# A Mamba and expert block on one core: the state copies and the halo copy on ScalarE, and every piece of the loop at a new step

## The chip, the cores and the metric

The kernel runs on one core of a Trainium2 chip. The metric is the device time of the program in microseconds (us); less is better. The kernel before has a median of 2373.8 us over 3 runs (2372.17 to 2380.85).

## What is computed

The block takes x (4 sequences of 1024 tokens, 256 wide), normalises it, and adds to x a bidirectional Mamba and a mixture of experts, both on the normalised input. Cut to what matters:

```python
def _mamba(x, in_w, conv_w, conv_b, xproj_w, dt_w, dt_b, A_log, Dp, out_w):
    xi, z = jnp.split(x @ in_w, 2, axis=-1)                   # E = 512 each
    xi = silu(causal depthwise conv of xi, 4 taps, + conv_b)
    dt, Bm, Cm = jnp.split(xi @ xproj_w, [16, 32], axis=-1)   # N = 16 states
    delta = jax.nn.softplus(dt @ dt_w + dt_b)
    def step(h, inp):                                         # over the tokens
        h = jnp.exp(d_t[..., None] * A) * h + (d_t * u_t)[..., None] * b_t[:, None, :]
        y = jnp.einsum('ben,bn->be', h, c_t)
    y = (ys + xi * Dp) * jax.nn.silu(z)
    return y @ out_w

xn = layernorm(x)
mamba = _mamba(xn, forward weights) + flip(_mamba(flip(xn), backward weights))
ffn   = top-2 of 8 experts, at most 1280 rows each, silu(g) * u, then w3, scattered back by weight
out   = x + mamba + ffn
```

All arithmetic is float32.

## The kernel before

Each sequence and direction is done in two units of 512 tokens: forward first half, forward second half, backward second half, backward first half. That makes 4 x 4 = 16 units, numbered by batch b and unit uu. The scan of a unit goes by state n (16 of them) and by group e of 128 channels (4 of them). An **iteration** covers 4 states, so 16 **steps** s = 4n + e; a unit has 4 iterations (q), the program 64 of them (g). Even units begin their scans with 0, odd units with the states that the unit before left in the tile `state`.

At each step the engines do a fixed core of work:

- ScalarE (ACT) makes the decay, exp(A * delta), 128x512, in `decay` (L1030), into one of two banks `ps_a`; at one step of an iteration (`third`) into the bank `ps_x` instead. `decay` of step s waits until scan s-2 has left the bank, save at the third step.
- GpSimd (POOL) makes delta*u*B for two steps at a time, 128x1024, in `product` (L718), into one of two tiles `bm`; product j serves steps 2j and 2j+1 and waits for scan 2j-3.
- VectorE (DVE) runs the scan of the step (L1718), which writes h, and then `add_state` (L1731), which multiplies a turned state of four steps earlier by c and adds it to y.
- TensorE (PE) turns h by four 128x128 transposes (`turn_states`, L1389) into one of two banks `ps_hT`. The turn at steps 0, 4, 8 and 12 waits for the scan of the step before; every turn waits for the add of two steps before, which frees the bank.

All other work is hung on steps in between: the prologue for the next unit (input projection `xi`, convolution, `proj`, `v`, softplus and `delta`, `c`, `y`), the epilogue of the unit before (`z`, gate, turn, output projection) and one block of 160 expert rows (`slots`, four pairs of gate and up products, `down`, `rows`, with gather and scatter DMAs by POOL). Each engine executes its own instruction stream in order, and the streams meet by semaphores. The order of each stream is written out by hand: four tables, `PE_AT`, `ACT_AT`, `DVE_AT` and `POOL_AT`, give the step of each piece. The function `due` looks up whether a piece stands at step s; a number of 16 or more means the next iteration's step less 16, a negative one the iteration before. Within a step each engine does its core work first and then the pieces in the order of the code.

```python
def due(step, s, before, now, after):
    return (before, now, after)[1 - step // STEPS] if step % STEPS == s else None
...
if j == 0 and before:
    save(before, NPI - 1)
if j in (3, 5, 7) and now:
    save(now, (j - 3) // 2)
```

The chain that the text below calls the **delta chain**: PE `v_in` (L1217) fills `ps_q`; ACT does `softplus_abs`, `softplus_exp`, `softplus_log` (L855, L860, L864); DVE adds them up in `delta` (L1618); `z_in` of PE (L1245) then waits for `delta`, since it writes the same bank `ps_q`. After it ACT does `tanh_z` (L878), and DVE `silu_z` (L1625).

The two functions that move: `save` copies the last column of h of four channel groups, 128x4, into `state` (POOL, L675, four times an iteration), and DVE's scan of a state two later waits for it before it overwrites h. `move_halo` copies three columns of `xi`, 128x12, from the tail to the head once the convolution has read it (POOL, L613, once an iteration).

Other lines that are spoken of: `tanh_g` L907 and `half_g` L913 (ACT, from the bank `ps_m` that the gate product filled), `times_up` L1645 (DVE, after gate and up), `times_gate` L639 (POOL, called "hidden" in the table), `tanh_conv` L832 (ACT, after the convolution), `make_u2` L1611 (DVE), the convolution's matmuls L1196, `gate_or_up` L1303, `down` L1316, `out_proj` L1273 (then ACT's L892), `ybr_out` L927, scatter L693, gather L683.

## Time and profile before

| what | value |
|---|---|
| median of 3 runs | 2373.8 us |
| the profiled execution, its own time | 2376.66 us |
| its span | 2375.0 us |
| busy, share of the span | PE 93%, DVE 91%, POOL 87%, ACT 69% |
| mean granted clock of TensorE | 0.973 of full speed |

The first 200 us or so normalise x, route the tokens and prepare the first unit; the 64 iterations fill nearly all the rest. In the trace one iteration is found by the instruction that stands in it once, for example DVE's `delta`. Rows of the timeline give start, duration, engine, line, operation and, in square brackets, how long the engine was idle before it and what ended that. Neighbouring instructions of one engine overlap at their ends, so what one costs its engine is read as the distance from its start to the next one's start.

### The profile page before, as it was taken

The numbers are of one execution on the slowest core, as the hardware profiler recorded it, in microseconds if no ns is written. First come the engines' busy times: TensorE is split into PE (matmuls) and PEld (weight loads), VectorE is DVE, ScalarE is ACT, GpSimd is POOL, SyncE is SP. The second block draws the span as 40 slices with busy tenths as digits, with TensorE's granted clock in tenths as the row PEclk, the third lists the DMA queues.
The fourth block names the chain that finished last, engine by engine and source line by source line (L and its number), as shares of the span: only waits on it lengthen the run. The fifth ranks groups of instructions, "written<-read, shape, count | busy, mean of one in ns | idle before, by whom it ended". The sixth has DMA issues, their size and how long they took to land.

```text
span 2375.0 us, 59103 instructions
## 1 busy us (share of the span) xinstructions
PE 2205.7 (93%) x16144; PEld 2028.5 (85%) x16144; DVE 2152.5 (91%) x2862; ACT 1641.5 (69%) x3169; POOL 2058.7 (87%) x1672
## 2 busy tenths in 40 slices
PE   6658899999999999999999999999999999999887
PEld 5558889889988998889888988988898898889776
DVE  7329999999999999999998999999999999999996
ACT  6546777777777777777776777777777777777553
POOL 0758899999999999989898998999999999999985
PEclk8659999999999999999999999999999999999999
DMA  5551212323222232223222222222223222211311
GB/s 191 104 192 60 81 46 52 90 54 79 69 65 65 48 96 52 65 72 85 70 48 71 51 79 72 65 77 60 72 54 89 52 78 72 65 42 36 90 40 20
DMA packets 117366, 170.44 MB, mean 72 GB/s; under 512 B 29171, under 2 KB 104819, under 8 KB 108853
## 3 DMA queue, kind: packets, MB, share of 16 engines
q1 hardware_dynamic: 87412, 138.01, 18.0%
q0 software_dynamic: 29696, 29.45, 9.0%
q8 instruction: 108, 1.77, 0.3%
q14 instruction: 150, 1.22, 0.2%
HBM read 137.56 MB, written 34.03 MB: 72 GB/s over the span
## 4 chain that ended last, share of the span: by engine, by line
PE 51%; DVE 16%; issue 15%; POOL 9%; ACT 6%; DMA 1%; DVEq 1%; ACTq 1%; POOLq 0%; SPq 0%
PE ps_m L1303 12%; PE ps_hT L1389 11%; DVE hy L1718 9%; PE ps_m L1316 9%; PE ps_x L1196 6%; POOL bm L718 6%; DVE hy L1731 4%; PE ps_q L1273 4%; PE ps_x L1206 2%; PE ps_q L1232 2%; DVE tg L1645 1%; POOL out L693 1%; PE ps_q L1265 1%; ACT ps_a L1030 1%; ACT th L864 1%
## 5 line engine op out<-in xcount | busy, mean ns | idle before, releaser
L1731 DVE SCALAR_TENSOR_TENSOR hy<-ps_hT,c_t,hy 128x512 f32<-128x512 f32 x1024 | 744.4, 727 | 48.4 <-PE ps_hT L1389 47.2
L718 POOL TENSOR_TENSOR bm<-duT,big 128x1024 f32<-128x1024 f32 x256 | 666.6, 2605 | 8.6 <-DVE hy L1718 5.2
L718 POOL TENSOR_TENSOR bm<-big 128x1024 f32<-128x1024 f32 x256 | 663.9, 2594 | 6.8 <-DVE hy L1718 3.4
L1389 PE MATMUL ps_hT<-cst,hy 128*128 128x128 f32 x4096 | 630.3, 277 | 38.9 <-DVE hy L1718 35.3
L1303 PE MATMUL ps_m<-xbT,wmoe 128*128 128x160 f32 x4096 | 624.9, 301 | 10.3 <-ACT gs L913 6.1
L1718 DVE TENSOR_TENSOR_SCAN hy<-ps_a,state,bm 128x512 f32<-128x512 f32 x480 | 611.3, 1274 | 4.5 <-ACT ps_a L1030 2.5
L1718 DVE TENSOR_TENSOR_SCAN hy<-ps_a,bm 128x512 f32<-128x512 f32 x480 | 581.8, 1213 | 28.2 <-POOL bm L718 18.2
L1303 PEld LDWEIGHTS ps_m<-xbT,wmoe 128*128 128x128 f32 x4096 | 573.6, 191 | 17.5 <-issue 13.0
L1389 PEld LDWEIGHTS ps_hT<-cst,hy 128*128 128x128 f32 x4096 | 479.8, 142 | 115.2 <-issue 78.2
L1030 ACT ACTIVATE ps_a<-big,negA 128x512 f32<-128x512 f32 x480 | 327.6, 691 | 94.8 <-DVE hy L1718 92.5
L1030 ACT ACTIVATE ps_a<-dT,negA 128x512 f32<-128x512 f32 x480 | 327.1, 691 | 63.3 <-DVE hy L1718 57.1
L1316 PE MATMUL ps_m<-hm,wmoe 128*128 128x160 f32 x2048 | 300.3, 299 | 1.9 <-POOL hm L639 1.9
L639 POOL TENSOR_TENSOR hm<-tg,gs 128x320 f32<-128x320 f32 x256 | 285.5, 1115 | 16.0 <-DVE tg L1645 8.3
L1316 PEld LDWEIGHTS ps_m<-hm,wmoe 128*128 128x128 f32 x2048 | 282.1, 190 | 2.7 <-POOL hm L639 2.6
L693 POOL DMA_INDIRECT out<-ybr,to_row x128 | 190.6, 1489 | 75.6 <-issue 68.2
L1196 PE MATMUL ps_x<-xi,taps 128*128 128x128 f32 x1536 | 200.9, 283 | 12.5 <-ACT ps_x L824 12.5
L1196 PEld LDWEIGHTS ps_x<-xi,taps 128*128 128x128 f32 x1536 | 191.0, 199 | 13.8 <-ACT ps_x L824 10.5
L907 ACT ACTIVATE tg<-ps_m 128x320 f32<-128x320 f32 x256 | 113.1, 442 | 104.3 <-PE ps_m L1303 103.0
L675 POOL COPY state<-hy 128x4 f32<-128x4 f32 (+1 forms) x256 | 108.6, 424 | 76.5 <-DVE hy L1718 76.5
L683 POOL DMA_INDIRECT xbr<-xf_d,from_row x128 | 123.1, 962 | 49.5 <-issue 37.1
L832 ACT ACTIVATE th<-ps_x 128x512 f32<-128x512 f32 x64 | 38.2, 597 | 183.1 <-PE ps_x L1196 183.1
L1245 PE MATMUL ps_q<-in_w,xnE 128*128 128x512 f32 x240 | 117.0, 610 | 28.7 <-issue 28.7
(158 smaller groups left out, 2962.2 us busy)
## 6 DMA issues: line engine op xcount, KB each, us to landing
big<-bT_d SPq DMA_DIRECT2D x64, 1024.0 KB, 5.0
wmoe<-in_w12T SPq DMA_DIRECT2D x64, 256.0 KB, 3.5
wmoe<-in_w3T SPq DMA_DIRECT2D x64, 128.0 KB, 3.4
xnP<-xnT_d SPq DMA_DIRECT2D x64, 128.0 KB, 4.5
xnE<-xnT_d SPq DMA_DIRECT2D x60, 128.0 KB, 2.1
out<-ygT POOLq DMA_DIRECT2D x60, 128.0 KB, 3.2
taps<-taps_d SPq DMA_DIRECT2D x8, 768.0 KB, 4.4
big<-in_x SPq DMA_DIRECT2D x8, 512.0 KB, 5.5
```

Source lines behind the costliest of these rows:

```text
L639: eng.tensor_tensor(hm[:, 2 * i:2 * i + 2, :].rearrange("p f c -> p (f c)"), tu[i % 2][:], gs[i % 2][:], ALU.mult).then_inc(hm_done, 1)
L683: eng.indirect_dma_start(xbr[:, j, :], None, xf_d, bass.IndirectOffsetOnAxis(ap=from_row[:, j, 0:1], axis=0)).then_inc(xb_in, 16)
L693: eng.indirect_dma_start(out, bass.IndirectOffsetOnAxis(ap=to_row[:, j, 0:1], axis=0), ybr[:, j * D:(j + 1) * D], None, bounds_check=TOKEN ...
L718: eng.tensor_tensor(bm[j % 2][:], duT[it.uu % 2][:, 2 * half:2 * half + 2, :], bbc[:, bass.ds(it.q % 2, 1), n, :].broadcast_to([P, 2, H]), ...
L1030: eng.activation((ps_x if third else ps_a[s % 2])[:, :], dT[it.uu % 2][:, e, :], ACT.Exp, scale=negA[DIR[it.uu]][:, bass.ds(it.q * NPI + n ...
L1196: ins = eng.matmul(ps_x[:, e * P:(e + 1) * P], taps[:, e * HALO + k, :], xi[:, e, off:off + P], start=False, stop=(k == HALO - 1), skip_gr ...
L1245: ins = eng.matmul(ps_q[:, :], xnE[:, k, :], in_w[d][:, k, E:2 * E], start=(k == 0), stop=(k == KD - 1))
L1303: ins = eng.matmul(ps_m[up][:, f * CH:(f + 1) * CH], w12[w][:, k, c0:c0 + P], xbT[:, k, :], start=(k == 0), stop=(k == KD - 1))
L1316: ins = eng.matmul(ps_m[0][:, k * CH:(k + 1) * CH], w3[w][:, f, k * P:(k + 1) * P], hm[:, f, :], start=(f == 0), stop=(f == FB - 1))
L1389: ins = eng.transpose(ps_hT[tt % 2][:, e * P:(e + 1) * P], h[n % 2][:, e, tt * P:(tt + 1) * P], ident)
L1718: eng.tensor_tensor_scan(h[n % 2][:, e, flip], ex_of(s)[:, flip], bm[s // 2 % 2][:, e % 2, flip], init, ALU.mult, ALU.add)\
L1731: eng.scalar_tensor_tensor(out=y[par][:, tt, :], in0=ps_hT[tt % 2][:, :], scalar=c_t[par][:, tt, bass.ds(it.q * NPI + n, 1)], in1=y[par][: ...
```

## The change

`save` and `move_halo` are taken out of GpSimd's stream and put into ScalarE's, as ACTIVATE instructions with the function Copy. The saves stand at ACT steps 6, 10, 13 and 17 (the next iteration's 1), the halo copy at step 1. The clearing of the halo at the start of a direction stays on GpSimd. All four tables get new numbers. No other function is touched.

```diff
-PE_AT = dict(zlast=3, xi=-6, conv=(-1, 0), proj=3, v=6, c=5, y=17, z=8, turn=13, out=(15, 15), slots=1,
-             gate=(7, 9, 12, 14), up=(7, 11, 14, 15), down=(18, 18, 20, 20), rows=22)
-ACT_AT = dict(zlast=4, xi=-5, conv=(-3, 0), tanh=1, proj=5, c=6, abs=7, softplus=7, log=8, y=20, z=9, turn=13,
-              out=16, slots=5, gate=(9, 10, 13, 15), half=(9, 10, 13, 15), down=22, rows=23, third=9, logset=3)
-DVE_AT = dict(zlast=5, u2=2, delta=7, z=9, up=(8, 12, 14, 16))
-POOL_AT = dict(halo=3, du=(5, 7), gated=6, hidden=(5, 7, 8, 9), gather=-6, accum=9, scatter=12)
+PE_AT = dict(zlast=3, xi=-6, conv=(-1, 0), proj=3, v=6, c=4, y=17, z=9, turn=13, out=(14, 15), slots=0,
+             gate=(7, 10, 11, 12), up=(7, 11, 13, 14), down=(19, 19, 20, 20), rows=22)
+ACT_AT = dict(halo=1, save=(6, 10, 13, 17), zlast=4, xi=-5, conv=(-4, -1), tanh=1, proj=5, c=6, abs=7,
+              softplus=7, log=8, y=19, z=9, turn=14, out=15, slots=3, gate=(9, 11, 12, 15),
+              half=(9, 10, 12, 16), down=22, rows=23, third=8, logset=3)
+DVE_AT = dict(zlast=5, u2=1, delta=7, z=9, up=(8, 11, 13, 15))
+POOL_AT = dict(halo=3, du=(5, 6), gated=6, hidden=(5, 7, 7, 9), gather=-6, accum=9, scatter=12)
...
-                eng.tensor_copy(dst, src).then_inc(halo, 1)
...
-                eng.tensor_copy(state[:, bass.ds(it.q * NPI + n, 1), :],
-                                h[n % 2][:, :, col:col + 1].rearrange("p e a -> p a e")).then_inc(saved, 1)
...
+                eng.activation(state[:, bass.ds(it.q * NPI + n, 1), :].rearrange("p a e -> p (a e)"),
+                               h[n % 2][:, :, col:col + 1].rearrange("p e a -> p (e a)"), ACT.Copy).then_inc(saved, 1)
...
+                eng.activation(dst, src, ACT.Copy).then_inc(halo, 1)
...
+                    for n, step in enumerate(ACT_AT["save"]):
+                        it = due(step, *near)
+                        if it:
+                            save(it, n)
...
+                    it = due(ACT_AT["halo"], *near)
+                    if it and it.pro:
+                        move_halo(DIR[(it.uu + 1) % UNITS], it.g + TT)
```

The order of the instructions moves as follows. PE, steps 6 to 11 of an iteration, from the dt projection on (`dtb` is its input, `xnE` that of `z_in`), before:

```order
L1217 MATMUL ps_q<-dtb,dt_w 128x128 x4
L1389 MATMUL ps_hT<-cst,hy 128x128 x4
L1303 MATMUL ps_m<-xbT,wmoe 128x160 x8
L1389 MATMUL ps_hT<-cst,hy 128x128 x4
L1245 MATMUL ps_q<-in_w,xnE 128x512 x2
L1389 MATMUL ps_hT<-cst,hy 128x128 x4
L1303 MATMUL ps_m<-xbT,wmoe 128x160 x4
L1389 MATMUL ps_hT<-cst,hy 128x128 x4
L1177 MATMUL ps_x<-xnP,in_w 128x128 x8
L1389 MATMUL ps_hT<-cst,hy 128x128 x4
L1303 MATMUL ps_m<-xbT,wmoe 128x160 x4
```

The same place in the changed kernel, where all lines below L600 have other numbers (L1391 is the turn, L1247 `z_in`, L1305 gate and up):

```order
L1219 MATMUL ps_q<-dtb,dt_w 128x128 x4
L1391 MATMUL ps_hT<-cst,hy 128x128 x4
L1305 MATMUL ps_m<-xbT,wmoe 128x160 x8
L1391 MATMUL ps_hT<-cst,hy 128x128 x8
L1247 MATMUL ps_q<-in_w,xnE 128x512 x2
L1391 MATMUL ps_hT<-cst,hy 128x128 x4
L1305 MATMUL ps_m<-xbT,wmoe 128x160 x4
L1179 MATMUL ps_x<-xnP,in_w 128x128 x8
L1391 MATMUL ps_hT<-cst,hy 128x128 x4
L1305 MATMUL ps_m<-xbT,wmoe 128x160 x8
```

`z_in` now has two turns ahead of it (x8) instead of one, and the second gate product has moved from step 9 to 10, its neighbour from 12 to 11.

POOL, from product 5 of an iteration to product 1 of the next (`hm` is `times_gate`, `duT` is `make_du`, `sz` is `gate_y`), before:

```order
L718 TENSOR_TENSOR bm<-big 128x1024
L675 COPY state<-hy 128x4
L639 TENSOR_TENSOR hm<-tg,gs 128x320
L622 TENSOR_TENSOR duT<-dT,u 128x2x128
L718 TENSOR_TENSOR bm<-big 128x1024
L630 TENSOR_TENSOR sz<-hy,sz 128x512
L718 TENSOR_TENSOR bm<-big 128x1024
L675 COPY state<-hy 128x4
L639 TENSOR_TENSOR hm<-tg,gs 128x320
L622 TENSOR_TENSOR duT<-dT,u 128x2x128
L718 TENSOR_TENSOR bm<-big 128x1024
L675 COPY state<-hy 128x4
```

and in the changed kernel (L705 is the product, L633 `times_gate`):

```order
L705 TENSOR_TENSOR bm<-big 128x1024
L633 TENSOR_TENSOR hm<-tg,gs 128x320
L616 TENSOR_TENSOR duT<-dT,u 128x2x128
L705 TENSOR_TENSOR bm<-big 128x1024
L616 TENSOR_TENSOR duT<-dT,u 128x2x128
L624 TENSOR_TENSOR sz<-hy,sz 128x512
L705 TENSOR_TENSOR bm<-big 128x1024
L633 TENSOR_TENSOR hm<-tg,gs 128x320 x2
L705 TENSOR_TENSOR bm<-big 128x1024 x2
```

The copies are gone, the two products at the turn of the iteration stand side by side, and the third `times_gate` now stands ahead of the first of them.

ACT, steps 15 to 3, in the changed kernel (L1025 is the decay, L873 the output of `out_proj`, L1007 `save`, L1015 `move_halo`, L813 `tanh_conv`):

```order
L1025 ACTIVATE ps_a<-big,negA 128x512
L888 ACTIVATE tg<-ps_m 128x320
L805 ACTIVATE ps_x<-ps_x,cv_b,cv_w 128x128 x2
L873 ACTIVATE ygT<-ps_q 128x256
L1025 ACTIVATE ps_a<-big,negA 128x512
L894 ACTIVATE gs<-ps_m 128x320
L1025 ACTIVATE ps_a<-big,negA 128x512
L1007 ACTIVATE state<-hy 128x4
L1015 ACTIVATE xi<-xi 128x4x3
L813 ACTIVATE th<-ps_x 128x512
```

Before, L892 (now L873) and the pair L824 (now L805) both stood one decay later, and neither copy was there.

## Rows read from the trace of the kernel before

**Rows 1.** The page, part 1, and the windows view of 280 us in steady state.

```profile
PE 2205.7 (93%) x16144; PEld 2028.5 (85%) x16144; DVE 2152.5 (91%) x2862; ACT 1641.5 (69%) x3169; POOL 2058.7 (87%) x1672
...
1320.00:1600.00 280.00, 272.88 (x2042) 252.07 (x2041) 267.36 (x322) 204.68 (x398) 255.73 (x207) 1.00 0.26 70
```

**Rows 2.** One source line, whole run: DVE's delta, L1618 (duration min/median/max, first and last start).

```profile
L1618 DVE SCALAR_TENSOR_TENSOR big<-ps_q,th x32: 680/692/693, 180.9 to 2198.7; 128x512 f32<-128x512 f32 x18, 128x512 f32 x14
```

**Rows 3.** Timeline of PE, one iteration from z_in to z_in.

```profile
1310.92 1.96 PE L1245 MATMUL ps_q<-in_w,xnE 128*128 128x512 f32 x4 [0.55 <-issue]
...
1314.67 1.95 PE L1177 MATMUL ps_x<-xnP,in_w 128*128 128x128 f32 x16
...
1316.90 1.25 PE L1303 MATMUL ps_m<-xbT,wmoe 128*128 128x160 f32 x8
1318.39 0.65 PE L1389 MATMUL ps_hT<-cst,hy 128*128 128x128 f32 x4 [0.24 <-DVE hy L1718]
1318.88 1.25 PE L1303 MATMUL ps_m<-xbT,wmoe 128*128 128x160 f32 x8
1319.96 0.60 PE L1389 MATMUL ps_hT<-cst,hy 128*128 128x128 f32 x4
1320.40 0.60 PE L1265 MATMUL ps_q<-cst,sz 128*128 128x128 f32 x4
...
1340.06 1.15 PE L1217 MATMUL ps_q<-dtb,dt_w 17*128 17x128 f32 x8
1341.14 0.66 PE L1389 MATMUL ps_hT<-cst,hy 128*128 128x128 f32 x4
1341.63 2.34 PE L1303 MATMUL ps_m<-xbT,wmoe 128*128 128x160 f32 x16
1343.81 0.60 PE L1389 MATMUL ps_hT<-cst,hy 128*128 128x128 f32 x4
1344.96 1.52 PE L1245 MATMUL ps_q<-in_w,xnE 128*128 128x512 f32 x3 [0.55 <-issue]
```

**Rows 4.** Timeline of DVE, the same iteration: two adds of state, and delta.

```profile
1322.13 0.72 DVE L1731 SCALAR_TENSOR_TENSOR hy<-ps_hT,c_t,hy 128x512 f32<-128x512 f32 x1
...
1328.95 0.75 DVE L1731 SCALAR_TENSOR_TENSOR hy<-ps_hT,c_t,hy 128x512 f32<-128x512 f32 x1 [0.80 <-PE ps_hT L1389]
...
1344.16 0.69 DVE L1618 SCALAR_TENSOR_TENSOR big<-ps_q,th 128x512 f32 x1 [0.79 <-ACT th L864]
```

**Rows 5.** Timeline of ACT, the same iteration.

```profile
1330.29 0.60 ACT L832 ACTIVATE th<-ps_x 128x512 f32<-128x512 f32 x1 [3.01 <-PE ps_x L1196]
...
1332.14 1.28 ACT L1078 ACT_TABLE_LOAD   x1
1333.44 0.69 ACT L1030 ACTIVATE ps_a<-dT,negA 128x512 f32<-128x512 f32 x1
...
1341.41 0.60 ACT L855 ACTIVATE th<-ps_q 128x512 f32<-128x512 f32 x1
```

**Rows 6.** Groups by line and form, whole run: the copies, and the nearest ACT instructions.

```profile
L675 POOL COPY state<-hy 128x4 f32<-128x4 f32 x144 | 59.9, 416 | 38.7 <-DVE hy L1718 38.7
L848 ACT ACTIVATE c_t<-ps_x 128x16 f32<-128x16 f32 x38 | 6.9, 182 | 9.6 <-PE ps_x L1223 9.1
L613 POOL COPY xi<-xi 128x12 f32<-128x12 f32 x60 | 11.7, 195 | 0.0
```

**Rows 7.** Timeline of POOL, the same iteration, around the save of the last state.

```profile
1326.68 0.19 POOL L675 COPY state<-hy 128x4 f32 x1 [1.11 <-DVE hy L1718]
...
1327.82 2.37 POOL L718 TENSOR_TENSOR bm<-duT,big 128x1024 f32<-128x1024 f32 x1
```

**Rows 8.** Lines and waits, whole run: DVE's scan (L1718) and its waits.

```profile
L1718 DVE TENSOR_TENSOR_SCAN hy<-ps_a,state,bm 128x512 f32<-128x512 f32 x480 | 611.3, 1274 | 4.5 <-ACT ps_a L1030 2.5
L1718 DVE TENSOR_TENSOR_SCAN hy<-ps_a,bm 128x512 f32<-128x512 f32 x480 | 581.8, 1213 | 28.2 <-POOL bm L718 18.2
...
DVE hy L1718 <- POOL bm L718: 18.2, 5, 15.0
```

More of the change, by code:

```diff
@@ L606, in zero_halo @@
                 eng.memset(xi[:, :, 0:HALO] if d == 0 else xi[:, :, P:P + HALO], 0.0).then_inc(halo0, 1)
-            def move_halo(d, ps):
-                held(tap, ps + 1)
-                tail, head = xi[:, :, P:P + HALO], xi[:, :, 0:HALO]
-                src, dst = (tail, head) if d == 0 else (head, tail)
-                eng.tensor_copy(dst, src).then_inc(halo, 1)
             def make_du(uu, q, ps, i):
@@ L669, in _ @@
             make_taps(1, taps1)
-            def save(it, n):
-                held(scan_done, it.g * 16 + (4 * n + 4 + SCAN0))
-                col = H - 1 if DIR[it.uu] == 0 else 0
-                eng.tensor_copy(state[:, bass.ds(it.q * NPI + n, 1), :],
-                                h[n % 2][:, :, col:col + 1].rearrange("p e a -> p a e")).then_inc(saved, 1)
             def gather_rows(g):
@@ L727, in iteration @@
                         product(now, j)
-                    if j == 0 and before:
-                        save(before, NPI - 1)
-                    if j in (3, 5, 7) and now:
-                        save(now, (j - 3) // 2)
                     near = [2 * j, before, now, after]
@@ L747, in iteration @@
                     if it and it.pro:
-                        d = DIR[(it.uu + 1) % UNITS]
-                        move_halo(d, it.g + TT)
                         if it.uu % 2 == 0 and isinstance(it.q, int) and it.q == TT - 1:
@@ L1020, in _, with save, move_halo @@
             eng.wait_ge(taps_out, 32)
+            def save(it, n):
+                held(scan_done, it.g * 16 + (4 * n + 4 + SCAN0))
+                col = H - 1 if DIR[it.uu] == 0 else 0
+                eng.activation(state[:, bass.ds(it.q * NPI + n, 1), :].rearrange("p a e -> p (a e)"),
+                               h[n % 2][:, :, col:col + 1].rearrange("p e a -> p (e a)"), ACT.Copy).then_inc(saved, 1)
+            def move_halo(d, ps):
+                held(tap, ps + 1)
+                tail, head = xi[:, :, P:P + HALO], xi[:, :, 0:HALO]
+                src, dst = (tail, head) if d == 0 else (head, tail)
+                eng.activation(dst, src, ACT.Copy).then_inc(halo, 1)
             def decay(it, s, third):
```

## The prediction

> **What bounds the kernel now.** I read the page's first part and the windows view first: in 280 us of steady state TensorE is busy for 272.88, VectorE for 267.36, GpSimd for 255.73, ScalarE for 204.68, and the granted clock is 1.00, the 2.4 GHz level [rows 1]. TensorE sets the pace, VectorE is close behind, and no engine can be sped up by taking a little work from GpSimd unless somebody waits for GpSimd. Next the length of an iteration. The `delta` of units with odd number writes `big`; the first belongs to iteration 0, the last to iteration 59, and they start at 180.9 and 2198.7 us [rows 2]: 2017.8 / 59 = 34.20 us per iteration. Sixty of the 64 iterations carry the full load of pieces, epilogue included, so **0.1 us per iteration is 6 us, or 0.25%**.
>
> Then the timelines of one iteration, to see where TensorE loses time. There are two places.
>
> - Before `z_in`. The turn at step 8 starts at 1343.81 and costs 0.44 (a turn's distance to its neighbour, 1319.96 to 1320.40), so `z_in` could start at 1344.25; it starts at 1344.96 [rows 3]. Lost: **0.71**. The profile calls it "issue", but `delta` on VectorE starts at 1344.16 and lasts 0.69, to 1344.85 [rows 4], and `z_in` waits for it. `delta` in turn waited 0.79 for ScalarE's logarithm, which is the end of the delta chain: dt projection over at 1341.14 [rows 3], first softplus step at 1341.41 [rows 5], `delta` at 1344.16.
> - Before the turn at step 12. The up product before it starts at 1316.90 and costs 1.08 (1318.88 to 1319.96); the turn could start at 1317.98 and starts at 1318.39, waiting for VectorE's scan [rows 3]. Lost: **0.41**.
>
> Together 1.12 of the 34.04 us from `z_in` to `z_in`. The other 32.9 are matmuls. VectorE loses as well: 0.79 ahead of `delta`, and 0.80 ahead of an add at 1328.95 whose turn came late [rows 4], since step 15 of TensorE holds out projection, an up product and half the convolution. GpSimd holds nobody up: VectorE's scans waited for its product five times in the whole run, 18.2 us, of which 15.0 at once [rows 8].
>
> **The change, part by part.** *The copies leave GpSimd.* Four saves and a halo copy, 0.42 us and 0.195 us by the groups [rows 6], and the wait of 1.11 us that the last save makes for scan 15 [rows 7]. That is 4 x 0.42 + 0.2 + 1.1 = 3.0 us at most. Since nobody waits for GpSimd, I cost this at **nothing**. It is cover for the rest: GpSimd is busy for 31.2 us of an iteration [rows 1] and waits 1.1 for that scan, and what remains, an estimated 1.8, is mostly the issue of its DMAs. With the copies left there, a faster loop would run into GpSimd after 1 us.
>
> *The copies arrive on ScalarE.* No row shows such an ACTIVATE with SBUF on both sides. The nearest row is the 128x16 copy into `c_t`, 0.182 us; the far bound is the same copy as GpSimd's record has it, 0.42 [rows 6]. I take 0.2, by the nearer row: 5 x 0.2 = 1.0 us per iteration, between 0.9 and 2.1. ScalarE is idle for 75.3 of 280 us, 9.2 per iteration [rows 1]. Where they stand: save 0, 1 and 2 at steps 6, 10, 13 come after decays that waited for a later scan than they need, so they add no wait. Save 3 falls into the wait for the convolution, 3.01 us now [rows 5]. Only the halo copy stands on a path: it goes between the convolution's end and `tanh_conv`, whose result `make_u2` needs, and `make_u2` moves a step (1.77 us) ahead. In the old timing VectorE comes to that place at 1331.8 (the add at 1328.95 [rows 4], then 0.67 for it, 0.40 for `times_up`, 1.13 for the scan, 0.64 for the next add); `tanh_conv` is over at 1330.89 [rows 5], or 1331.1 with the halo copy. Room 0.7, cost **nothing**; with 0.42 for the copy still nothing. The Trainium skill, "ScalarE: Activation LUTs", section "What ACT_TABLE_LOAD costs", gives an ACTIVATE with immediate operands as 186 ns plus 0.833 ns per element. By it the four saves and the halo copy would be an estimated 0.95 us per iteration; the 128x16 row is a little below that rule.
>
> *`z_in` from step 8 to 9.* TensorE does one more turn, 0.44 us, while `delta` is on its way; that turn needs only the add of step 7, which is ahead of `delta` on VectorE. The loss of 0.71 becomes 0.27. Gain **0.44**. What hangs behind: `tanh_z` and `silu_z` start off `z_in`, which starts at the same distance behind `delta` as before.
>
> *The second gate product from step 9 to 10, an up product beside the third gate from step 12 and 14 to 11 to 13.* Between `z_in` and the turn of step 12 TensorE now has two gate products, one up product, `xi` and turns 10 and 11: 1.79 + 0.44 + 1.08 + 1.79 + 0.44 + 2 x 1.08 = 7.7 (1.79 is the 1.95 of `z_in` and `xi` less the overlap of 0.16 [rows 3]), so this turn stands 7.9 us behind `delta`. Scan 11 ends 7.5 us behind it in an even unit: four scans of 1.13 and three adds of 0.64 (the durations [rows 8, 4] less an overlap of 0.08), 0.39 for `times_up`, 0.60 for `silu_z`. In an odd unit, whose scans take 1.274 instead of 1.213 us [rows 8], it is 7.8. The wait of 0.41 is gone. Gain **0.41**.
>
> *Step 15 of TensorE gets lighter* (an up product and half of the out projection go to 14), so VectorE's wait of 0.80 mostly goes. VectorE isn't the bound; gain nothing, but the slack goes back into its lead.
>
> *New waits.* Up product 3 now stands at step 14 and needs VectorE's `times_up` of step 13. By the same counting TensorE is there at 12.7 us behind `delta` and `times_up` is done at 12.7 in even units, 12.9 in odd. Bounds: 0 and 0.5, if VectorE is half an up product later; I take 0 and 0.2, and 0.1 more in odd units for the turn of step 3. Mean **-0.15**. On ScalarE the out projection's copy stands before decay 16 instead of behind it, which puts scan 0 behind TensorE's out projection: decay ready at about 16.5, VectorE there at 16.4, cost nothing while the delta wait (0.79) absorbs it. On GpSimd two `times_gate` stand ahead of product 0 and wait for step 13's `times_up`: from there 0.8 + 2.4 us to the product's end, while VectorE needs 0.4 + 4 x 0.9 + 0.3 to scan 0. Cost nothing, with 0.2 to spare in the mean; this is where GpSimd's freed time is spent. DMA queues: the order on SP's and GpSimd's is as before, and the loads have most of an iteration of room.
>
> **Sum.** 0.44 + 0.41 - 0.15 = 0.70 us per iteration; 60 times that is 42 us. The first four iterations have no epilogue and gain a little less, the start (200 us) and the end don't change: I take **42 us**. The profiled execution took 2376.66 us, 0.12% above the median, with a span of 2375.0; 2376.7 - 42 = 2334.7, and against the median 2373.8 - 42 = 2332. Bounds: all 1.12 us gone is 67 us (2307); a new wait of 0.5 in every iteration instead of 0.15 is 21 us (2353).
>
> **Rivals.**
>
> *1. More than that (chance 0.14, about 2305).* The waits at `z_in` go wholly because the delta chain itself gets shorter, and no new one comes. For it: everything that feeds it is moved by little. Against: the chain from dt projection to `delta` is the same five instructions.
>
> *2. Step 3 of ScalarE is too full (chance 0.15, about 2365).* Between decays 3 and 4 it now has the two `xbT` copies, `y` and the table load; before, `xbT` stood at step 5 and `y` behind the next decay. Table load to next decay costs 1.30 us (1332.14 to 1333.44) [rows 5], so decay 4 is over some 24.1 us behind `delta`, with VectorE there at 24.2. Should it come 1.3 us later, VectorE's idle 0.8 ahead of `delta` absorbs most, 0.5 us stays and the net gain is 0.15 us per iteration, 9 us. The row speaks against it: the instruction behind the load starts at once. The same page and section of the Trainium skill counts a drain of about 1.38 us beside the load of 1.283 for every switch, which would be this case; the trace shows the 1.283 and no drain.
>
> *3. Slower (chance 0.09, about 2400).* VectorE becomes the bound, by `times_up` at step 13. Its up product stands behind the turn of step 13 and the gate's turn: 0.44 + 0.44 + 1.08 + 0.26 for the way = 2.2 us from the start of that turn, and 0.64 of it VectorE spends in the add. As long as TensorE leads there (turn at 1319.96, add at 1322.13: 2.17 now [rows 3, 4]) nothing waits. If the lead falls to under 0.5 us, VectorE waits up to 1.3 us an iteration, and GpSimd's product 0, queued behind it, adds 0.4. VectorE is busy 32.6 us an iteration [rows 1], and with a delta wait of 0.3 that makes 34.6, 0.45 more than now: +27 us. It decides at a lead of 1.6 us at step 13; I expect 2.0.
>
> *4. The copies don't leave GpSimd, or come back as something dearer.* The order of the instructions excludes the first; a table reload for Copy would be the second, but Copy stands among tanh, exp and logarithm now, with two loads an iteration. No chance worth counting.
>
> **How the numbers follow.** Forecast (2312 to 2353): 0.62. Rival 1: 0.14, rival 2: 0.15, rival 3: 0.09. A measurement of this kernel can tell 0.5% from no change, so the bound of faster is 2362. A third of rival 2 lies below it: faster 0.81, same 0.10, slower 0.09. The range reaches from 2303 (rival 1) to 2368 (rival 2) and leaves out rival 3 and the ends. One stall of 6 us that any run may have at a loop's edge lies within it.
>
> **What would show it.** Right: iterations of 33.4 to 33.6 us between deltas; the gap before `z_in` about 0.3; no wait before the turn of step 12; TensorE busy for over 274 of 280 us; ScalarE's five copies at 0.2 us each, its busy share up by 3 points; GpSimd with waits of over 1 us ahead of the third `times_gate`. Wrong: waits of VectorE for a decay at step 4 (rival 2) or for `times_up` and product 0 (rival 3), or a wait of TensorE of over 0.4 us for `times_up` before the last up product.

## The result, and the profile after

The changed kernel takes 2365.4 us (median of 7 runs, 2359.5 to 2367.0) against 2376.5 for the kernel before (median of 7 runs on the same chip; the first three of them gave the 2373.8 known so far): a ratio of 0.9948, interval 0.9933 to 0.9963. It is faster, by **11 us**, where 42 were forecast; 2365.4 lies within the range of 2303 to 2368, near its upper end. The profiled execution took 2365.93 us with a span of 2363.9.

First the page's first part (busy time of each engine) and the windows view (the same for one stretch of time) of the changed kernel, as in [rows 1].

```profile
PE 2223.5 (94%) x16144; PEld 2026.2 (86%) x16144; DVE 2151.5 (91%) x2862; ACT 1684.8 (71%) x3485; POOL 2014.1 (85%) x1356
...
1320.00:1600.00 280.00, 276.68 (x2071) 252.81 (x2070) 269.67 (x324) 212.11 (x439) 253.50 (x168) 1.00 0.27 70
```

In steady state TensorE is busy for 276.7 of 280 us instead of 272.9. ScalarE has gained 7 us and GpSimd lost 2. Now the row that answers to [rows 2], `delta`, which is L1620 here:

```profile
L1620 DVE SCALAR_TENSOR_TENSOR big<-ps_q,th x32: 691/692/693, 187.3 to 2180.9; 128x512 f32<-128x512 f32 x18, 128x512 f32 x14
```

This one row splits the run in three. The 59 iterations between its ends take 1993.6 us instead of 2017.8: 33.79 each instead of 34.20. What lies ahead of the first has grown from 180.9 to 187.3, and what follows the last, up to the end of the span, from 176.3 to 183.0.

| | before | after | difference |
|---|---|---|---|
| start, to the first of these `delta` | 180.9 | 187.3 | +6.4 |
| 59 iterations | 2017.8 | 1993.6 | -24.2 |
| from the last to the end | 176.3 | 183.0 | +6.7 |
| span | 2375.0 | 2363.9 | -11.1 |

So three things went another way than forecast: the loop gave 0.41 us per iteration instead of 0.70, and both ends lost, where nothing was expected. Of what the forecast named as signs, TensorE's busy time, the two waits and the price of the copies came as it said, and none of its signs of being wrong showed; but the iterations are longer than the 33.4 to 33.6 us that it gave.

The two places in the loop, in an even unit (timeline of TensorE, after):

```profile
1337.73 1.04 PE L1391 MATMUL ps_hT<-cst,hy 128*128 128x128 f32 x8
1338.89 1.96 PE L1247 MATMUL ps_q<-in_w,xnE 128*128 128x512 f32 x4
...
1344.43 2.34 PE L1305 MATMUL ps_m<-xbT,wmoe 128*128 128x160 f32 x16
1346.60 0.60 PE L1391 MATMUL ps_hT<-cst,hy 128*128 128x128 f32 x4
1347.04 1.25 PE L1305 MATMUL ps_m<-xbT,wmoe 128*128 128x160 f32 x8
```

Two turns cost 0.87; from 1337.73 to `z_in` are 1.16, so it loses 0.29, where the kernel before lost 0.71 and the forecast was 0.27. Two gate products and an up product later the turn of step 12 follows its neighbour after 2.17, the plain cost of 16 such matmuls: the wait of 0.41 is gone. Over all full iterations the two losses were 0.69 and 0.42 us in even units before, 0.67 and 0.63 in odd ones, and are 0.30 and 0.01, 0.24 and 0.00 now. Read at these two places the change has done all that it was meant to do. Next, the stretch from one iteration to the next, in an odd unit: TensorE's, VectorE's and ScalarE's timelines, after.

```profile
1451.40 1.03 PE L1275 MATMUL ps_q<-out_w,ygT 128*128 128x256 f32 x4
1452.54 1.33 PE L1305 MATMUL ps_m<-xbT,wmoe 128*128 128x160 f32 x8
...
1454.14 1.03 PE L1275 MATMUL ps_q<-out_w,ygT 128*128 128x256 f32 x4
...
1459.77 0.60 PE L1391 MATMUL ps_hT<-cst,hy 128*128 128x128 f32 x4
1460.85 0.66 PE L1391 MATMUL ps_hT<-cst,hy 128*128 128x128 f32 x4 [0.48 <-DVE hy L1733]
1461.34 2.34 PE L1318 MATMUL ps_m<-hm,wmoe 128*128 128x160 f32 x16
```

```profile
1457.03 1.28 DVE L1720 TENSOR_TENSOR_SCAN hy<-ps_a,state,bm 128x512 f32<-128x512 f32 x1 [0.57 <-PE ps_hT L1391]
...
1460.07 0.73 DVE L1733 SCALAR_TENSOR_TENSOR hy<-ps_hT,c_t,hy 128x512 f32<-128x512 f32 x1
```

```profile
1455.29 0.38 ACT L873 ACTIVATE ygT<-ps_q 128x256 f32<-128x256 f32 x1 [2.01 <-PE ps_q L1275]
1455.89 0.69 ACT L1025 ACTIVATE ps_a<-big,negA 128x512 f32<-128x512 f32 x1 [0.22 <-issue]
```

ScalarE waits 2.01 us for the second half of the out projection (over at 1455.17), copies it, and only then makes decay 16, the decay of the next iteration's scan 0, over at 1456.58. Scan 0 on VectorE starts at 1457.03, after 0.57 of idleness, and everything behind it on VectorE comes as much later. The add of step 1 is over at 1460.80, and the turn of step 3 on TensorE, which waits for it, starts at 1460.85, 0.6 late. This is one of the longer waits of scan 0: from one iteration to the next it lies between 0 and 0.72 us, 0.32 on average in even and 0.30 in odd units.

### The profile page after: what moved, and what is told of

Read it like the earlier page. It is cut to its first block, busy times and chain, and to the rows that moved or that the text cites. A ratio compares the mean times of both kernels' runs of the same rounds, so it can differ in the third digit from the quotient of the medians.

```text
span 2363.9 us, 59165 instructions
## 1 busy us (share of the span) xinstructions
PE 2223.5 (94%) x16144; PEld 2026.2 (86%) x16144; DVE 2151.5 (91%) x2862; ACT 1684.8 (71%) x3485; POOL 2014.1 (85%) x1356
## 4 chain that ended last, share of the span: by engine, by line
PE 82%; DVE 6%; issue 5%; ACT 3%; POOL 2%; DMA 1%; DVEq 0%; ACTq 0%; SPq 0%; POOLq 0%
PE ps_m L1305 20%; PE ps_hT L1391 18%; PE ps_m L1318 12%; PE ps_x L1198 7%; PE ps_q L1247 4%; PE ps_x L1179 4%; PE ps_q L1275 4%; DVE hy L1720 3%; PE ps_x L1208 3%; PE ps_q L1219 3%; DVE hy L1733 2%; PE ps_q L1234 2%; POOL bm L705 1%; PE ps_q L1267 1%; PE ps_m L1330 1%
## 5 line engine op out<-in xcount | busy, mean ns | idle before, releaser
L705 POOL TENSOR_TENSOR bm<-big 128x1024 f32<-128x1024 f32 x256 | 652.5, 2555 | 37.4 <-DVE hy L1720 36.4
L705 POOL TENSOR_TENSOR bm<-duT,big 128x1024 f32<-128x1024 f32 x256 | 651.2, 2551 | 27.2 <-DVE hy L1720 19.7
L1391 PE MATMUL ps_hT<-cst,hy 128*128 128x128 f32 x4096 | 610.7, 278 | 32.1 <-DVE hy L1733 24.1
L1305 PE MATMUL ps_m<-xbT,wmoe 128*128 128x160 f32 x4096 | 627.7, 301 | 12.9 <-DVE tg L1647 5.3
L1305 PEld LDWEIGHTS ps_m<-xbT,wmoe 128*128 128x128 f32 x4096 | 570.6, 191 | 34.4 <-issue 32.1
L1391 PEld LDWEIGHTS ps_hT<-cst,hy 128*128 128x128 f32 x4096 | 469.2, 142 | 113.5 <-DVE hy L1733 76.5
L1025 ACT ACTIVATE ps_a<-big,negA 128x512 f32<-128x512 f32 x480 | 328.7, 689 | 87.8 <-DVE hy L1720 82.8
L1025 ACT ACTIVATE ps_a<-dT,negA 128x512 f32<-128x512 f32 x480 | 327.1, 689 | 60.3 <-DVE hy L1720 53.4
L633 POOL TENSOR_TENSOR hm<-tg,gs 128x320 f32<-128x320 f32 x256 | 300.7, 1178 | 65.1 <-DVE tg L1647 65.1
L1318 PEld LDWEIGHTS ps_m<-hm,wmoe 128*128 128x128 f32 x2048 | 287.4, 193 | 0.1
L1647 DVE SCALAR_TENSOR_TENSOR tg<-tg,ps_m 128x320 f32<-128x320 f32 x256 | 123.5, 482 | 3.5 <-PE ps_m L1305 3.3
L894 ACT ACTIVATE gs<-ps_m 128x320 f32<-128x320 f32 x256 | 110.3, 431 | 21.2 <-PE ps_m L1305 20.1
L1275 PE MATMUL ps_q<-out_w,ygT 128*128 128x256 f32 x480 | 123.5, 380 | 0.0
```

Of the source, the lines that this page charges most:

```text
L633: eng.tensor_tensor(hm[:, 2 * i:2 * i + 2, :].rearrange("p f c -> p (f c)"), tu[i % 2][:], gs[i % 2][:], ALU.mult).then_inc(hm_done, 1)
L705: eng.tensor_tensor(bm[j % 2][:], duT[it.uu % 2][:, 2 * half:2 * half + 2, :], bbc[:, bass.ds(it.q % 2, 1), n, :].broadcast_to([P, 2, H]), ...
L1025: eng.activation((ps_x if third else ps_a[s % 2])[:, :], dT[it.uu % 2][:, e, :], ACT.Exp, scale=negA[DIR[it.uu]][:, bass.ds(it.q * NPI + n ...
L1275: ins = eng.matmul(ps_q[:, 0:D], ygT[:, e * P:(e + 1) * P], out_w[d][:, e, :], start=(e == 0), stop=(e == ET - 1))
L1305: ins = eng.matmul(ps_m[up][:, f * CH:(f + 1) * CH], w12[w][:, k, c0:c0 + P], xbT[:, k, :], start=(k == 0), stop=(k == KD - 1))
L1318: ins = eng.matmul(ps_m[0][:, k * CH:(k + 1) * CH], w3[w][:, f, k * P:(k + 1) * P], hm[:, f, :], start=(f == 0), stop=(f == FB - 1))
```

## Experiments

Most change one entry of a table, in the changed kernel or in the one before. Medians are of 4 to 12 runs each and come with the ratio to the kernel before, on the same chip. The chips differ: the kernel before took 2376.5 us beside the changed kernel, 2380.2 beside the first four experiments (`down`, `out`, the two with the copies), 2378.7 beside `slots` at 1, all three together, `z_in` at 9 and the late up product, and 2378.9 beside the other three. So across groups the ratios are to be compared, not the microseconds. "Even/odd" is the mean iteration between deltas in even and odd units, without the first four and one long one at a loop's edge: 34.08/34.25 before, 33.55/33.88 after.

**Down at 18.** `-down=(19, 19, 20, 20)` `+down=(18, 18, 20, 20)` in `PE_AT`: a down product again stands between the turns of steps 2 and 3.

> The changed kernel with the first two down products back at step 2 (18 in the table) instead of 3. Theory A: the moved down products left two turns side by side on TensorE, and the second waits for VectorE's add (0.15 us an iteration in even units, 0.4 in odd), and the gap lets the clock fall in the last unit. Then this run loses that wait: 12 to 18 us in the loop and up to 6 at the end, 2342 to 2353 us, ratio 0.985 to 0.990 to the kernel before. Theory B: VectorE is the bound in odd units, whatever TensorE does; then the wait only moves, 2362 to 2368, ratio 0.994 to 0.997.

Measured: 2348.3 us, 0.9871 (0.9850 to 0.9892), 0.8% below the changed kernel. The loop takes 1986.5 us, 7 less (33.40/33.79); the end 174.3, 8.7 less. The time is that of theory A, by luck in part: the loop gave less than the 12 to 18 us that it was to give, and the end more than 6. In the loop the wait moves one turn on, as this row of its TensorE timeline shows in an odd unit:

```profile
1461.09 0.65 PE L1391 MATMUL ps_hT<-cst,hy 128*128 128x128 f32 x4 [0.55 <-DVE hy L1720]
```

The turn of step 4 now waits for scan 3, which is theory B's mechanism. The cover for step 3 is no cure for a VectorE that is late.

**Out projection's copy at 16.** `-out=15` `+out=16` in `ACT_AT`: decay 16 again ahead of the copy.

> The changed kernel with ScalarE's copy of the out projection back behind the decay of scan 0 (step 16 instead of 15). Theory A2: this copy, which waits 2.0 us for TensorE, holds back the decay and so scan 0 by 0.3 us (even) to 0.6 us (odd), and this lateness returns as TensorE's wait at the turn of step 3. Then the wait of scan 0 is gone and the iteration is 0.1 to 0.3 us shorter: 2347 to 2359 us, ratio 0.988 to 0.993. Theory B (VectorE has slack ahead of delta that absorbs it, as the prediction put it): 2362 to 2368 us, ratio 0.994 to 0.997.

Measured: 2346.5 us, 0.9859 (0.9837 to 0.9881), a little more than theory A2 gave. The loop takes 1978.8 us, 15 less (33.33/33.53); the end is 181.5, 1.5 less. The same stretch of an odd unit, in ScalarE's, VectorE's and TensorE's timelines of this kernel:

```profile
1444.04 0.69 ACT L1025 ACTIVATE ps_a<-big,negA 128x512 f32<-128x512 f32 x1 [0.53 <-DVE hy L1720]
...
1445.53 0.38 ACT L873 ACTIVATE ygT<-ps_q 128x256 f32<-128x256 f32 x1 [0.44 <-PE ps_q L1275]
```

```profile
1446.61 1.27 DVE L1720 TENSOR_TENSOR_SCAN hy<-ps_a,state,bm 128x512 f32<-128x512 f32 x1
```

```profile
1450.00 1.07 PE L1391 MATMUL ps_hT<-cst,hy 128*128 128x128 f32 x8
1450.91 2.34 PE L1318 MATMUL ps_m<-hm,wmoe 128*128 128x160 f32 x16
```

The decay is ready before the copy's wait begins. Scan 0 waits for nothing, and the turns of steps 2 and 3 stand together and cost 0.91, where they cost 1.57 in the changed kernel. TensorE's timeline up to the turn of step 15 is the same in both kernels to 0.02 us, counted from `delta`; so that turn, which the profile names as what ended VectorE's 0.57, was not its cause. A wait for several semaphores is put down to the last of them; here the decay, over at 1456.58, was late too, and without its lateness there is no wait.

The sum over the loop agrees. From the start of the turn of step 2 to what follows the turn of step 3 TensorE takes, without the four and the one iteration left out above, 1.10 us in even and 1.25 in odd units in the changed kernel (0.87 to 1.36, and 0.87 to 1.71), and 0.87 and 0.91 in this one: 0.23 and 0.34 less, which is all of the 0.22 and 0.35 us that the iterations are shorter. Scan 0 waits 0.02 us at most in any of them.

**Copies on GpSimd, with the new tables.** `save` and `move_halo` go back into GpSimd's stream, and come out of ScalarE's.

> The changed kernel's tables, with the saves and the halo copy on GpSimd as before. As the prediction put it, GpSimd's relief is only cover: GpSimd waits 0.7 to 1.0 us an iteration now, the copies cost 0.15 to 0.3 us each, so the loop runs into GpSimd by at most 0.3 us an iteration: 2365 to 2383 us, ratio 0.994 to 1.003. If the move is what brings the gain: 2376 us or more, ratio 1.000 or more. If the copies on ScalarE cost something: below 2360, ratio under 0.993.

Measured: 2361.2 us, 0.9925 (0.9908 to 0.9943), iterations 33.53/33.87 as after (33.55/33.88). The ratio is at the edge of what was expected if the copies cost ScalarE something, but its interval and that of the changed kernel (0.9933 to 0.9963) overlap, and the iterations do not show it.

**Only the copies moved.** The kernel before with its own tables, `save` and `move_halo` on ScalarE at the steps that the change gives them.

> The kernel before, its tables unchanged, with the saves at ScalarE's steps 6, 10, 13 and 17 and the halo copy at 1. The prediction costs both sides at nothing: 2372 to 2381 us, ratio 0.998 to 1.002. If GpSimd's relief is worth something by itself: 2365 or less, ratio under 0.996. If ScalarE's copies delay decays: 2385 or more, ratio over 1.004.

Measured: 2376.2 us, 0.9993 (0.9981 to 1.0005); iterations 34.07/34.26. By these two the move of the copies is worth nothing that the iterations show, in either direction.

**The slots' transposes at step 1.** `-slots=0` `+slots=1` in `PE_AT`.

> The changed kernel with the expert rows' transposes (slots) back at TensorE's step 1 instead of 0. In the first iteration they wait 7.5 us for the first gather, and the second half of the convolution stands behind them. Theory: the 5 us that the start lost come from this alone: 2357 to 2362 us, ratio 0.991 to 0.994, the first delta of the loop at 181 to 183 us instead of 187, iterations unchanged. Rival: the start was lost by make_u2's earlier step or by chance: 2364 to 2367, ratio 0.994 to 0.996, first delta at 186 to 188.

Measured: 2358.6 us, 0.9912 (0.9888 to 0.9937), the loop as after (33.55/33.88). The first `delta` comes at 185.7 us instead of 187.3, later than the 181 to 183 expected. In the changed kernel's TensorE timeline the start looks like this, and below it VectorE's (its first scan of the loop, and `make_u2`):

```profile
170.38 0.80 PE L1287 MATMUL ps_m<-cst,xbr 80*128 80x80 f32 x4 [7.49 <-DMA xbr<-xf_d,from_row]
170.97 2.85 PE L1198 MATMUL ps_x<-xi,taps 128*128 128x128 f32 x12
```

```profile
162.52 2.34 DVE L1720 TENSOR_TENSOR_SCAN hy<-ps_a,bm 128x512 f32<-128x512 f32 x2 [14.19 <-POOL bm L705]
...
174.76 0.69 DVE L1613 SCALAR_TENSOR_TENSOR u<-th,ps_x 128x512 f32<-128x512 f32 x1 [9.90 <-ACT th L813]
```

TensorE waits 7.49 us for the first gather of expert rows, and the second half of the convolution, on which VectorE's `make_u2` depends through `tanh_conv`, stands behind that wait; in the kernel before it stood ahead of it. VectorE waits 9.90 us there. Over all kernels of this study this wait is 9.4 to 10.4 us with `slots` at 0 (4 kernels) and 0 to 2.8 with 1 (9 kernels, before and those below included), and from the first scan to the first `delta` are 24.2 to 25.2 us with 0 (24.7 on average) and 18.3 to 20.0 with 1 (19.1). So the gather costs the start about 5.5 us. That this run's `delta` came only 1.6 us earlier is because its first scan began at 166.5 instead of 162.5; this beginning lies between 161.5 and 166.5 from kernel to kernel, and why is not shown. The rest of what this run gained lies in its end, 179.8 instead of 183.0; it is taken up below.

**All three together.** `down=(18, 18, 20, 20)`, `slots=1` and ScalarE's `out=16` in the changed kernel.

> The changed kernel with all three put back: down products at 18, the out projection's copy at 16, slots at 1. If the three causes are apart (turn of step 3, decay of scan 0, start), even units take 33.2 to 33.35 us an iteration and odd ones 33.4 to 33.5, the end is 9 us shorter and the start 5: 2330 to 2339 us, ratio 0.979 to 0.984. If the first two are one and the same wait: 2341 to 2346, ratio 0.984 to 0.987.

Measured: **2330.8 us, 0.9798 (0.9773 to 0.9824)**. It beats both kernels; by the ratios it is 1.5% below the changed kernel. The windows view and `delta`:

```profile
1320.00:1600.00 280.00, 278.16 (x2083) 255.04 (x2081) 272.24 (x327) 215.52 (x444) 255.62 (x169) 1.00 0.26 67
```

```profile
L1620 DVE SCALAR_TENSOR_TENSOR big<-ps_q,th x32: 691/692/693, 183.6 to 2159.9; 128x512 f32<-128x512 f32 x18, 128x512 f32 x14
```

That is 1976.3 / 59 = 33.50 us per iteration, TensorE busy for 278.2 of 280 us, and an end of 172.1 us. The time is what was expected of three causes apart, but in the loop the first two are one: with the copy at 16 the iterations take 33.33/33.53, and `down` at 18 beside it leaves them at 33.32/33.49. What `down` adds lies in the end.

**What `z_in` at 9 is worth alone.** The kernel before with `-z=8` `+z=9` in `PE_AT`, nothing else.

> The kernel before with one number changed, z_in at step 9 instead of 8. Theory (the prediction's term): the wait before z_in falls from 0.71 to 0.27, 0.44 us an iteration, 26 us: 2345 to 2355 us, ratio 0.987 to 0.991. Rival: without the other moves the gained time comes back as a longer wait before the turn of step 12, which waits for VectorE's scan: 2370 to 2378 us, ratio 0.996 to 1.000.

Measured: 2379.8 us, 1.0002 (0.9987 to 1.0017), iterations 34.08/34.25: **nothing**. Its TensorE timeline in an even unit, at the same two places:

```profile
1314.67 1.04 PE L1389 MATMUL ps_hT<-cst,hy 128*128 128x128 f32 x8
1315.82 1.96 PE L1245 MATMUL ps_q<-in_w,xnE 128*128 128x512 f32 x4
...
1321.40 1.25 PE L1303 MATMUL ps_m<-xbT,wmoe 128*128 128x160 f32 x8
1323.30 0.65 PE L1389 MATMUL ps_hT<-cst,hy 128*128 128x128 f32 x4 [0.64 <-DVE hy L1718]
```

The wait before `z_in` is down to 0.28 as forecast, but the turn of step 12, which could start at 1321.40 + 1.08 = 1322.48, starts at 1323.30: 0.82 lost instead of 0.41. What TensorE won before `z_in` it waits for scan 11, almost at once; on average over the even units the first loss falls from 0.69 to 0.25 and the second grows from 0.42 to 0.78.

**And undone in the best kernel.** All three together, with `-z=9` `+z=8`.

> As the run with all three put back (ratio 0.980, 33.32 us even, 33.49 odd), but z_in at TensorE's step 8 as in the kernel before. The run with z_in moved alone showed 0. Theory: the loop in the kernel before was closed by VectorE's scan 11 and the turn of step 12, and z_in is worth its 0.44 us only once that turn no longer waits: then this run loses 0.35 to 0.45 us an iteration, 33.7 even and 33.9 odd, 21 to 27 us: ratio 0.988 to 0.992. Rival: z_in's step is worth nothing here either, since VectorE's delta sets the pace in both: ratio 0.979 to 0.983.

Measured: 2350.6 us, 0.9876 (0.9857 to 0.9895), iterations 33.74/33.81: here `z_in` at 9 is worth 0.42 in even and 0.32 in odd units. The row of `z_in` shows the 0.56 of "issue" again, and the turn of step 12 does not wait. This kernel has the gate's and up's moves without `z_in`'s, and its iterations are 0.34 and 0.44 us shorter than before, where the forecast gave these moves 0.41 (it also has all other new entries; the gate's and up's alone were not tried). So the two moves are not alike: `z_in`'s is worth 0 without the others, the others are worth their price without `z_in`'s.

**The last up product a step later.** All three together with `up=(7, 11, 13, 15)` on TensorE and `up=(8, 11, 13, 16)` on VectorE.

> As the run with all three put back, and the last up product at TensorE's step 15 with its times_up at VectorE's 16, as in the kernel before. Theory: the wait of the up product for times_up (0.08 us even, 0.27 odd) goes, 0.1 to 0.2 us an iteration, 6 to 12 us less than the run without it. Rival: the heavier step 15 makes the turn of step 16 late for VectorE and the out projection's half gains nothing: no less than it, or up to 6 us more.

Measured: 2336.3 us, 0.9822 (0.9797 to 0.9848). The loop is 4.3 us shorter (33.20/33.45), the end 6.7 longer, 178.8. The loop still had something to give there; the end takes it away. So the time is the rival's, and the loop the theory's at half its size.

**Copies on GpSimd, at the faster pace.** All three together, with the copies where the kernel before had them.

> As the run with all three put back (ratio 0.980), but with the saves and the halo copy on GpSimd. The prediction called their move cover: with 33.4 us iterations GpSimd, with 31 us of work and its copies at 0.15 to 0.3 us each, would be late with product 2 or 4 by up to 0.2 us: ratio 0.980 to 0.985. If GpSimd has room for them even so, ratio 0.977 to 0.981 and the move is worth nothing at any pace tried.

Measured: 2331.5 us, 0.9798 (0.9782 to 0.9814), iterations 33.32/33.50 against 33.32/33.49. GpSimd's longest wait for another engine (in total, times, longest), first all three together, then with the copies back:

```profile
POOL hm L633 <- DVE tg L1647: 64.2, 64, 3.1
```

```profile
POOL hm L640 <- DVE tg L1646: 47.0, 60, 3.3
```

GpSimd waits for `times_up` in either kernel, 1.0 or 0.8 us in an iteration. What the copies take comes out of this wait, and the iterations are the same.

**`make_u2` at 2.** All three together with `-u2=1` `+u2=2` in `DVE_AT`.

> As the run with all three put back (ratio 0.980), but make_u2 at VectorE's step 2 as in the kernel before. The prediction costs its earlier step at nothing: VectorE reaches it 0.7 us after the convolution's tanh is done. Then proj on TensorE, step 3, gets its input one step later (22.2 us behind delta, needed at 23.0) and still in time: ratio 0.978 to 0.982. Rival: in odd units it comes late for proj, 0.1 to 0.3 us an iteration: ratio 0.982 to 0.986.

Measured: 2330.9 us, 0.9803 (0.9786 to 0.9819), iterations 33.33/33.51: nothing, by either name of the step.

## Why the prediction was right in direction and wrong in size

**Right: what bounds the kernel, and the two places.** TensorE sets the pace and gained. The wait before `z_in` fell to 0.29 (0.27 forecast), and the wait before the turn of step 12 went. When the faults below are taken out, in the kernel with all three, the loop runs at 33.50 us per iteration, 0.70 below the kernel before (2017.8 - 1976.3 = 41.5 us over 59). That is the forecast of the loop, waits included: the up product 3 at step 14 waits 0.08 us on average in even units (0 forecast) and 0.27 in odd ones (0.2), as in the row above: 1452.54 - 1451.40 is 1.14, and the half out projection costs 0.87.

**Right: the copies' price and the table load.** These groups of the changed kernel answer to [rows 6]:

```profile
L1007 ACT ACTIVATE state<-hy 128x4 f32<-128x4 f32 x144 | 29.0, 202 | 0.0
L1007 ACT ACTIVATE state<-hy 128x4 f32 x112 | 22.5, 201 | 0.0
L1015 ACT ACTIVATE xi<-xi 128x12 f32<-128x12 f32 x60 | 12.9, 216 | 91.2 <-PE ps_x L1198 91.2
```

0.20 and 0.22 us, as taken, and no save waits. By the rule in the Trainium skill, "ScalarE: Activation LUTs", section "What ACT_TABLE_LOAD costs", they would be 0.19 and 0.20: close, a little low. Rival 2, the full step 3 on ScalarE, did not come about:

```profile
1360.99 1.28 ACT L1080 ACT_TABLE_LOAD   x1
1362.28 1.30 ACT L1025 ACTIVATE ps_a<-dT,negA 128x512 f32<-128x512 f32 x2
```

Load to next decay is 1.29 us, as after each of the 132 loads; the drain that the same section counts beside it is not seen here either. The time of 2365 which rival 2 gave was reached by another way. (By its own terms, 0.70 less 0.5, it would have kept 0.20 us an iteration and not 0.15.) Rival 3 did not appear: VectorE waited 3.3 us in the whole run for an up product, and four times for GpSimd's product (20.1 us, of which 14.2 at once), much as before.

**The first step that failed: "decay ready at about 16.5, VectorE there at 16.4, cost nothing while the delta wait (0.79) absorbs it".** Two things in it were wrong.

The count left out the way from ScalarE to VectorE. An even unit shows it, in ScalarE's timeline of the changed kernel and then VectorE's:

```profile
1354.54 0.69 ACT L1025 ACTIVATE ps_a<-dT,negA 128x512 f32<-128x512 f32 x1
```

```profile
1354.77 0.48 DVE L1647 SCALAR_TENSOR_TENSOR tg<-tg,ps_m 128x320 f32<-128x320 f32 x1
1355.54 1.22 DVE L1720 TENSOR_TENSOR_SCAN hy<-ps_a,bm 128x512 f32<-128x512 f32 x1 [0.28 <-ACT ps_a L1025]
```

The decay is over at 1355.23 and VectorE's `times_up` at 1355.25: a tie, at 16.5 us counted, as the forecast counts, from where VectorE is done with `delta` (1338.70), so both came out as forecast. Yet the scan starts at 1355.54, 0.31 behind the decay's end. In 22 of the 27 even iterations counted above it is 0.29 to 0.31. In the odd iteration above it was 0.45, and in odd units up to 0.79; why it is longer there stays open.

And the wait was set against the wrong slack. The forecast looked at who is idle on VectorE's own line, 0.79 ahead of `delta`. VectorE is still idle there in the changed kernel, for 0.48 in this iteration. But the change also moved the down products from between the turns of steps 2 and 3 to behind them. TensorE now comes to the turn of step 3 early, meets VectorE's lateness there, 12 us ahead of the next `delta`, and passes it on. It loses 0.23 on average in even units and 0.38 in odd ones, by the sums given with the run of `out=16`. The term "and 0.1 more in odd units for the turn of step 3" had the place and a fraction of the size: "-0.15" for all new waits was about -0.45, some 0.2 of it ahead of the up product and 0.3 at this turn. The run with `out=16` shows the cause, as it takes 0.22 and 0.35 us out of an even and an odd iteration; the run with `down` at 18 shows the place, as it takes the wait from this turn, and most of it comes back at the next.

**The second: "the start (200 us) and the end don't change".** They cost 13 of the 31 missing us. (The forecast also took sixty iterations for full ones. Sixty have the prologue, but only 56 have prologue and epilogue; it said itself that the first four gain less, and gave no number.) No row of the forecast looked at the end. There the last unit has no prologue, so TensorE has less work between the same waits for VectorE. The changed kernel, TensorE's timeline in the last unit, then the windows of the same stretch:

```profile
2269.62 0.66 PE L1391 MATMUL ps_hT<-cst,hy 128*128 128x128 f32 x4 [1.60 <-DVE hy L1733]
2271.45 1.12 PE L1391 MATMUL ps_hT<-cst,hy 128*128 128x128 f32 x4 [1.18 <-DVE hy L1733]
2272.36 4.47 PE L1318 MATMUL ps_m<-hm,wmoe 128*128 128x160 f32 x16
2276.63 2.34 PE L1259 MATMUL ps_q<-in_w,xnP 128*128 128x512 f32 x4
```

```profile
2265.00:2272.00 7.00, 3.53 (x23) 2.39 (x22) 6.39 (x8) 3.86 (x9) 6.54 (x5) 0.91 0.20 29
2272.00:2279.00 7.00, 7.00 (x25) 5.72 (x24) 4.26 (x5) 1.13 (x3) 5.68 (x4) 0.60 0.09 23
```

TensorE idles 1.60 and 1.18 us ahead of the turns of steps 2 and 3 and is busy for half of 7 us. The first wait is there with `down` at 18 too (1.59); the second is not, as the down products then fill it. In the next 7 us its granted clock is 0.60 on average, so most of that time at the lower level, 1.2 GHz: 16 matmuls of the down product take 4.27 us instead of 2.17 (2276.63 - 2272.36). VectorE then waits for the next turn, that of step 4, ahead of which `down` and a product of the last unit's epilogue (`z`, L1259) now stand in a row:

```profile
2279.53 0.75 DVE L1733 SCALAR_TENSOR_TENSOR hy<-ps_hT,c_t,hy 128x512 f32<-128x512 f32 x1 [3.28 <-PE ps_hT L1391]
```

There are three such places in the last unit, with 1.99, 3.28 and 1.90 us; the 16 matmuls of the down product take 3.85, 4.27 and 3.85 us at them. The 150 us from the start of the last `delta` on, that is over the same work in each kernel, before, after, with `down` at 18, and with all three, by the windows view:

```profile
2198.70:2348.70 150.00, 127.21 (x852) 110.34 (x850) 145.66 (x172) 80.06 (x152) 130.06 (x97) 0.99 0.22 54
```

```profile
2180.90:2330.90 150.00, 129.77 (x811) 108.29 (x810) 139.01 (x165) 79.14 (x164) 125.15 (x78) 0.95 0.22 53
```

```profile
2174.90:2324.90 150.00, 134.03 (x863) 111.93 (x861) 147.02 (x175) 82.77 (x171) 128.83 (x81) 0.98 0.22 54
```

```profile
2159.90:2309.90 150.00, 134.76 (x879) 112.79 (x877) 148.75 (x178) 83.26 (x171) 130.03 (x82) 0.99 0.23 54
```

VectorE's busy time is the third sum in each row: 145.7, 139.0, 147.0, 148.8. The 6.7 us that it lacks after the change are the 6.7 that the end has grown by, and they are back with `down` at 18. With the changed tables, the five kernels with `down` at 18 have an end of 171.2 to 174.3, the late up product's 178.8 aside; the four with 19 have 179.8 to 183.3.

It takes both, the order and the clock. The run with `slots` at 1 has the order of the changed kernel, but at the third place its clock stayed at 1.00; these are rows of its TensorE's and VectorE's timelines:

```profile
2302.89 2.34 PE L1318 MATMUL ps_m<-hm,wmoe 128*128 128x160 f32 x16
2305.07 1.88 PE L1259 MATMUL ps_q<-in_w,xnP 128*128 128x512 f32 x4
```

```profile
2307.42 0.75 DVE L1733 SCALAR_TENSOR_TENSOR hy<-ps_hT,c_t,hy 128x512 f32<-128x512 f32 x1 [0.22 <-PE ps_hT L1391]
```

The 16 matmuls take 2.18 us, and VectorE waits 0.22 instead of 1.90. At the second place they take 3.08 and it waits 1.63 instead of 3.28; the end is 3.2 us shorter. And with `down` at 18 the clock falls too, twice in the last unit (0.70 and 0.68 over 4 us, the group takes 3.13 and 3.63 us), but the group then stands ahead of the turn of step 3, where TensorE in the changed kernel waits 1.18 us, and VectorE waits 0.47 at most for a turn. Why the clock stayed up in one place and fell in the others is not shown.

The start's part, 5.5 us, is the gather ahead of the convolution, shown above.

**A third step was unsound and cost nothing here: the two gains were added as if they stood alone.** They summed rightly, because both edits were made. But the reasons given were one for each wait, and the run with `z_in` alone at 9 shows that 0.44 us before `z_in` was worth 0 while the turn of step 12 still waited for scan 11. A reading that fits both runs with `z_in` moved is that TensorE and VectorE run round one loop: `delta`, the scans to scan 11, the turn of step 12, and on to the dt projection and the next `delta`. As long as TensorE waits for scan 11, the time from `delta` to that turn is VectorE's, and TensorE's work in it is free.

**And the cover.** "With the copies left there, a faster loop would run into GpSimd after 1 us" did not come true as far as it was tried: 0.7 us per iteration were gained with the copies on GpSimd, at no cost. That the save's wait of 1.11 for scan 15 stands in the place of waits that GpSimd has anyway is argued from the two rows of its waits, and was not tried apart. The move of the copies, the part that names the change, is worth nothing at either pace. The entries not named here (`c`, `y`, the convolution's, `gate` and `half` on ScalarE, `third`, GpSimd's) were not tried apart.

That the range held the result is luck: its upper end came from rival 2, which had another mechanism. The forecast's own case ended at 2353, with a new wait of 0.5 in every iteration, and the start and the end were in none of the cases.

## What to carry to other kernels

Ask of each late instruction which engine meets it first, not which engine has slack in the end: if the edit also moves other work from in front of the waiting place to behind it, the slack further on is of no use. When the end of a ScalarE instruction and VectorE's arrival tie, count about 0.3 us for the way between them. A wait taken away on the engine that sets the pace is worth something only if no later wait of the same engine is for the partner that it runs in a loop with. And an order tuned for the full iterations is to be read again in the first and last, where pieces are missing: ask there what stands in a row ahead of the instruction that another engine waits for, and what it takes at the lower clock.

## What the runs showed of the hardware

A copy of 128x4 from SBUF to SBUF takes 0.20 us on ScalarE, all 256 of them; on GpSimd its record shows 0.42 [rows 6], yet moving them all gave no time back (0.9993, and 0.9798 against 0.9798). From the end of a decay on ScalarE to the start of the scan on VectorE that waited for it were 0.29 to 0.31 us in even units, and up to 0.79 in odd ones; from VectorE's add to TensorE's turn 0.05 (1460.80 to 1460.85). A stretch in which TensorE was busy for 3.53 of 7 us was followed by 7 us at a granted clock of 0.60, in which one group of 16 matmuls took 4.27 us instead of 2.17; in the 280 us of steady state it is 1.00. The idle times ahead were 1.60 and 1.18 us; behind idle times of 1.28 and 1.18, in the run with `slots` at 1, the clock stayed at 1.00. And the same wait before `z_in` that cost 0.32 to 0.42 us an iteration in one kernel cost 0 in another.
